# A two-part transformer kernel's attention stage: where its small products stand, and which banks they use

## The edit

The second layer's product y is made and read in four quarters (one in step 13, one in 14, two in 15) where there were two halves (steps 14 and 15). Three of the maxima's transposes (nm) move to the middle of a step, behind the weighted sum. The MLP's first products (g) use the ring of four banks, still read by ScalarE. The rings' positions count on over the batches. The other small products, and the statistics of both layer norms, stand in other steps. No arithmetic is added or left out.

```diff
--- before.py
+++ after.py
@@ -1017,17 +1017,20 @@
 ST_BANKS, MX_BANKS = 3, 4
 
 
+MID = {1: [("nm", 0, 1)], 9: [("nm", 0, 3)], 13: [("nm", 1, 0)]}
 SMALL = [
-    [], [("nm", 0, 1), ("ot", -1, 3)], [], [("xt", 1, 0)],
-    [("kp", 1, 0)], [("nm", 0, 2), ("qp", 1, 0)], [("ot", 0, 0)], [("v", 1, 0)],
-    [("ft", -1, 0)], [("nm", 0, 3), ("ot", 0, 1)], [("g", -1, 0)], [("g", -1, 1)],
-    [("g", -1, 2)], [("nm", 1, 0), ("g", -1, 3)], [("ot", 0, 2), ("y", -1, 0)], [("y", -1, 1)]]
-FOR_ACT = ("v", "g")
+    [("ot", -1, 3)], [("xt", 1, 0)], [("kp", 1, 0)], [],
+    [("qp", 1, 0)], [("nm", 0, 2)], [("ot", 0, 0)], [("v", 1, 0)],
+    [("ft", -1, 0), ("ot", 0, 1)], [("g", -1, 0)], [("g", -1, 1)], [("g", -1, 2)],
+    [("g", -1, 3), ("ot", 0, 2)], [("y", -1, 0)], [("y", -1, 1)], [("y", -1, 2), ("y", -1, 3)]]
+FOR_ACT = ("v",)
+STATS_NEXT = {7: (0, 1), 9: (2, 3), 11: ()}
+STATS_LAST = {3: (0, 1), 5: (2, 3), 6: ()}
 LAST_MLP = ("ft", "g", "y")
 FIRST_INPUT = ("xt", "kp", "qp", "v")
 BY_BOTH = ("xt",)
 BY_POOL = ("kp", "qp", "ft")
-IN_ACT = FOR_ACT + BY_BOTH + BY_POOL + ("nm",)
+IN_ACT = ("v", "g", "nm") + BY_BOTH + BY_POOL
 
 
 def ahead_of(k):
@@ -1038,8 +1041,11 @@
 ST_RING, MX_RING = [], []
 for _k, _small in enumerate(SMALL):
     _rel, _s = ahead_of(_k)
-    ST_RING += [("st", 0, _k * HG + _j) for _j in range(HG)] + [one for one in _small if one[0] in FOR_ACT]
-    MX_RING += [("mx", _rel, _s * HG + _j) for _j in range(HG)] + [one for one in _small if one[0] not in FOR_ACT]
+    for _half, _more in ((0, MID.get(_k, [])), (2, _small)):
+        ST_RING += [("st", 0, _k * HG + _half + _j) for _j in range(2)]
+        MX_RING += [("mx", _rel, _s * HG + _half + _j) for _j in range(2)]
+        for _one in _more:
+            (ST_RING if _one[0] in FOR_ACT else MX_RING).append(_one)
 ST_PLACE = {one: _p for _p, one in enumerate(ST_RING)}
 MX_PLACE = {one: _p for _p, one in enumerate(MX_RING)}
 
...
@@ -1166,10 +1172,16 @@
 
             return slice(32 * j, 32 * j + 32)
 
-        def bank_of(name, rel, n):
-            if name in FOR_ACT:
-                return ST[ST_PLACE[name, rel, n] % ST_BANKS]
-            return MX[MX_PLACE[name, rel, n] % MX_BANKS]
+        def spot(B, name, rel, n):
+
+            if name == "st" or name in FOR_ACT:
+                return B.number * len(ST_RING) + ST_PLACE[name, rel, n]
+            return B.number * len(MX_RING) + MX_PLACE[name, rel, n]
+
+        def bank_of(B, name, rel, n):
+            if name == "st" or name in FOR_ACT:
+                return ST[spot(B, name, rel, n) % ST_BANKS]
+            return MX[spot(B, name, rel, n) % MX_BANKS]
 
         def program(batch_steps):
 
...
@@ -1384,6 +1396,9 @@
                             weights_out(B + -1, GRP - 1)
                         elif j == 1 and k % T == 0:
                             weights_out(B, k // T - 1)
+                        if j == 1:
+                            for name, rel, n in MID.get(k, []):
+                                small(B, rel, name, n)
                     for name, rel, n in SMALL[k]:
                         small(B, rel, name, n)
 
...
@@ -1430,36 +1445,32 @@
                         osum[:, :, n * HG * DH:(n + 1) * HG * DH].rearrange("p t (j e) -> p t j e", j=HG),
                         o[:, :, :, 0:DH], rden[:].broadcast_to([P, T, HG, DH]), ALU.mult).then_inc(used["ot"].sem, 1)
                 elif name == "y":
-                    half = slice(2 * n, 2 * n + 2)
                     dve.wait_ge(made["y"].sem, C.at(made["y"], n + 1))
                     dve.wait_ge(xfb_ready.sem, C.at(xfb_ready, 1))
-                    if not C.first and not C.start:
+                    if n == 0 and not C.first and not C.start:
                         dve.wait_ge(stored[p].sem, C.at_own(stored[p], 0))
-                    nc.vector.scalar_tensor_tensor(out=res[p][:, half], in0=m[:, 0:2], scalar=0.5, in1=xfb[:, half],
+                    nc.vector.scalar_tensor_tensor(out=res[p][:, n], in0=m[:, n], scalar=0.5, in1=xfb[:, n],
                                                    op0=ALU.mult, op1=ALU.add).then_inc(used["y"].sem, 1)
 
             def side(B, k):
                 prv, ahead = B + -1, B + 2
-                if ahead.exists and not ahead.first and k in (13, 14, 15):
+                if ahead.exists and not ahead.first and k in STATS_NEXT:
                     p = ahead.parity
-                    if k == 13:
+                    if k == min(STATS_NEXT):
                         dve.wait_ge(loaded[p].sem, ahead.at_own(loaded[p], 16))
-                    if k < 15:
-                        if k == 13:
-                            dve.wait_ge(mv_ready["1"].sem, ahead.at(mv_ready["1"], 0))
-                        stats("1", x[p], (0, 1) if k == 13 else (2, 3))
-                    else:
+                        dve.wait_ge(mv_ready["1"].sem, ahead.at(mv_ready["1"], 0))
+                    stats("1", x[p], STATS_NEXT[k])
+                    if k == max(STATS_NEXT):
                         dve.wait_ge(rs_ready["1"].sem, ahead.at(rs_ready["1"], 0))
                         dve.wait_ge(xn_ready.sem, ahead.at(xn_ready, 0))
                         total("1")
-                if prv.mlp and k in (3, 4, 5):
-                    if k == 3:
+                if prv.mlp and k in STATS_LAST:
+                    if k == min(STATS_LAST):
                         dve.wait_ge(xf_ready.sem, prv.at(xf_ready, 1))
                         if not prv.start:
                             dve.wait_ge(mv_ready["f"].sem, prv.at(mv_ready["f"], 0))
-                    if k < 5:
-                        stats("f", xf, (0, 1) if k == 3 else (2, 3))
-                    else:
+                    stats("f", xf, STATS_LAST[k])
+                    if k == max(STATS_LAST):
                         if not prv.start:
                             dve.wait_ge(zf_ready.sem, prv.at(zf_ready, 0))
                         total("f")
...
@@ -1509,29 +1520,25 @@
                 pe.matmul(flat(bank), wl, flat(a), start=False, stop=False)
                 return pe.matmul(flat(bank), wh, flat(b), start=False, stop=True)
 
-            def wait_bank(B, ring, banks, place):
-
-                at, q = B, place
-                while not at.before:
-                    if q >= banks:
-                        q -= banks
-                    else:
-                        at, q = at + -1, max(v for v in range(len(ring)) if v % banks == place % banks)
-                    name, rel, n = ring[q]
-                    other = at + rel
-                    if other.has(name):
-                        pe.wait_ge(used[name].sem, other.at(used[name], n + 1))
+            def wait_bank(B, name, rel, n):
+
+                ring, banks = (ST_RING, ST_BANKS) if name == "st" or name in FOR_ACT else (MX_RING, MX_BANKS)
+                at = spot(B, name, rel, n) - banks
+                while at >= -len(ring):
+                    batch, place = at // len(ring), at % len(ring)
+                    last, last_rel, last_n = ring[place]
+                    other = B + (batch - B.number + last_rel)
+                    if other.has(last):
+                        pe.wait_ge(used[last].sem, other.at(used[last], last_n + 1))
                         return
+                    at -= banks
 
             def small(B, rel, name, n):
                 C = B + rel
                 if not C.has(name):
                     return
-                if name in FOR_ACT:
-                    wait_bank(B, ST_RING, ST_BANKS, ST_PLACE[name, rel, n])
-                else:
-                    wait_bank(B, MX_RING, MX_BANKS, MX_PLACE[name, rel, n])
-                m = bank_of(name, rel, n)
+                wait_bank(B, name, rel, n)
+                m = bank_of(B, name, rel, n)
                 if name in ("kp", "qp"):
                     pe.wait_ge(used["xt"].sem, C.at(used["xt"], 1))
                     r = "wk" if name == "kp" else "wq1"
@@ -1560,10 +1567,9 @@
                         mm = pe.transpose(m[:, t], oTs[n % 2][:, t], w["ident"][:])
                 elif name == "y":
                     pe.wait_ge(used["g"].sem, C.at(used["g"], FT))
-                    for t in range(2):
-                        for f in range(FT):
-                            mm = pe.matmul(m[:, t], hid[f][:, 2 * n + t], w["w2"][:, f], start=(f == 0),
-                                           stop=(f == FT - 1), skip_group_check=True)
+                    for f in range(FT):
+                        mm = pe.matmul(m[:, n], hid[f][:, n], w["w2"][:, f], start=(f == 0), stop=(f == FT - 1),
+                                       skip_group_check=True)
                 else:
                     pe.wait_ge(fl_ready.sem, C.at(fl_ready, 1))
                     mm = product(m, w["w1h"][:, n], w["w1l"][:, n], fh, fl)
@@ -1576,9 +1582,8 @@
                 g, u = k // T, k * HG + j
                 if k % T == 0 and j == 0:
                     pe.wait_ge(shift_in[g].sem, B.at(shift_in[g], 16 * T))
```

(21 more changed lines are left out.)

## The computation

```python
def _layernorm(x, axis=-1, eps=1e-05): ...           # (x - mean) / sqrt(var + eps)

def _L1_attn_ref(x, ln_scale, ln_bias, wq, wk, wv):  # 16 heads of 8
    xn = _layernorm(x, ln_scale, ln_bias)
    q, k, v = ((xn @ w).reshape(bs, sl, h, hd).transpose(0, 2, 1, 3) for w in (wq, wk, wv))
    scores = jnp.einsum('bhid,bhjd->bhij', q, k)
    probs = jax.nn.softmax(scores / jnp.sqrt(jnp.float32(HIDDEN_DIM)), axis=-1)
    out = jnp.einsum('bhij,bhjd->bhid', probs, v)
    return out.transpose(0, 2, 1, 3).reshape(bs, sl, -1) + xn

def _L1_ffn_ref(x, w1, b1, w2, b2):                  # 128 -> 512 -> 128
    h = jax.nn.relu(jnp.einsum('bsd,dw->bsw', x, w1) + b1)
    return jnp.einsum('bsw,wd->bsd', h, w2) + b2

# x: (16, 512, 128) float32
x = x + 0.5 * _L0_ffn_ref(_layernorm(x, axis=-1), ...)   # mixture of experts    (front)
x = x + _L0_attn_ref(_layernorm(x, axis=-1), ...)        # linear attention      (front)
x = x + 0.5 * _L0_ffn_ref(_layernorm(x, axis=-1), ...)   # mixture of experts    (front)
x = x + 0.5 * _L1_ffn_ref(_layernorm(x, axis=-1), ...)   # MLP                   (front)
x = x + _L1_attn_ref(_layernorm(x, axis=-1), ...)        # softmax attention     (back)
x = x + 0.5 * _L1_ffn_ref(_layernorm(x, axis=-1), ...)   # MLP                   (back)
return x
```

## Where the time went without the edit

| | |
|---|---|
| median of three runs | 2044.38 us |
| the profiled execution, its own time | 2047.08 us |
| its span in the trace | 2045.0 us |
| PE busy over the span | 1926.4 us (94%) |
| DVE busy | 1538.4 us (75%) |
| ACT busy | 1170.9 us (57%) |
| POOL busy | 670.2 us (33%) |
| PE, DVE, ACT busy in 1400 to 1500 us (in the back) | 97.44, 87.19, 80.24 us |
| granted TensorE clock in that stretch | 1.00 |

### One profiled run, no edit

How to read it: one execution, slowest core, us unless ns; L and a number is a source line. 1 busy time by engine, 2 the same in 40 slices (tenths; PEclk the granted TensorE clock), 3 DMA queues, 4 the chain that set the end, 5 groups by cost and what they waited for, 6 DMA issues and landing times. The chain is left out here.

```text
span 2045.0 us, 34433 instructions
## 1 busy us (share of the span) xinstructions
PE 1926.4 (94%) x12468; PEld 1330.6 (65%) x12468; DVE 1538.4 (75%) x3854; ACT 1170.9 (57%) x2210; POOL 670.2 (33%) x766
## 2 busy tenths in 40 slices
PE   3999999999999999999999899999999999999997
PEld 2888888888888888888888634444444444444434
DVE  5766776767676776677666788888888888888881
ACT  2444444444444444444444268878778888877874
POOL 2423433343333432343323133333333333333311
PEclk9999999999999999999999879999999999999998
DMA  3000000000000000000100222222222222222210
GB/s 128 7 11 1 11 11 11 11 1 12 11 12 1 12 11 11 1 12 11 37 6 1 72 78 84 84 83 80 79 84 84 84 84 84 84 82 73 75 43 11
DMA packets 49992, 85.81 MB, mean 42 GB/s; under 512 B 6752, under 2 KB 11104, under 8 KB 49760
## 3 DMA queue, kind: packets, MB, share of 16 engines
q1 hardware_dynamic: 47920, 81.85, 12.6%
q10 hardware_dynamic: 1904, 1.78, 0.3%
HBM read 49.26 MB, written 34.87 MB: 41 GB/s over the span
## 5 line engine op out<-in xcount | busy, mean ns | idle before, releaser
L1479 DVE TENSOR_REDUCE b_nm<-b_MX 128x1 f32<-128x512 f32 x1024 | 650.6, 684 | 90.6 <-PE b_MX L1594 81.9
L1371 ACT ACTIVATE b_pr<-b_ST 128x512 f32<-128x512 f32 x1024 | 550.4, 601 | 156.9 <-PE b_ST L1581 155.0
L514 ACT ACTIVATE s<-G 128x512 f32<-128x512 f32 x306 | 182.7, 597 | 350.8 <-PE G L834 348.0
L839 PE MATMUL Y<-w_wd,h 128*128 128x128 f32 x2448 | 329.1, 277 | 17.5 <-DVE h L677 16.2
L668 DVE TENSOR_TENSOR su<-U,s 128x512 f32<-128x512 f32 x272 | 187.1, 688 | 191.8 <-PE U L834 112.8
L839 PEld LDWEIGHTS Y<-w_wd,h 128*128 128x128 f32 x2448 | 305.7, 192 | 33.3 <-DVE h L677 24.0
L1594 PE MATMUL b_MX<-b_kt,b_qt 32*128 32x512 f32 x768 | 260.1, 501 | 6.6 <-DVE b_nm L1479 3.6
L1581 PEld LDWEIGHTS b_ST<-b_qt,b_kt 32*128 32x128 f32 x768 | 94.6, 182 | 228.1 <-ACT b_pr L1371 122.0
L1581 PE MATMUL b_ST<-b_qt,b_kt 32*128 32x512 f32 x768 | 233.7, 496 | 2.6 <-ACT b_pr L1371 1.4
L677 DVE TENSOR_TENSOR h<-C,su 128x512 f32<-128x512 f32 x272 | 188.1, 691 | 9.3
L832 PE MATMUL G<-xh,w_wgh 128*128 128x512 f32 x306 | 145.4, 475 | 0.0
(11 more groups left out here) (295 smaller groups left out, 3676.9 us busy)
## 6 DMA issues: line engine op xcount, KB each, us to landing
b_kt<-staging SPq DMA_DIRECT2D x48, 256.0 KB, 3.3
b_qt<-staging SPq DMA_DIRECT2D x48, 256.0 KB, 3.5
staging<-e_khi SPq DMA_DIRECT2D x32, 256.0 KB, 2.9
staging<-e_qhi SPq DMA_DIRECT2D x32, 256.0 KB, 3.1
xin<-in_x SPq DMA_DIRECT2D x17, 256.0 KB, 2.8
mid<-xo SPq DMA_DIRECT2D x16, 256.0 KB, 2.0
staging<-e_klo SPq DMA_DIRECT2D x16, 256.0 KB, 3.0
staging<-e_qlo SPq DMA_DIRECT2D x16, 256.0 KB, 3.0
```

Source lines behind the costliest of these rows:

```text
L514: nc.scalar.activation(sbuf_s[n % 2][:], G[n % 2][:], ACT.Silu).then_inc(act_done.sem, 1)
L839: mm = pe.matmul(bank[:, t], hid[:, t], wd, start=(first and t == 0), stop=True, skip_group_check=True)
L1371: nc.scalar.activation(pr[k % 2][:, j], bank[:].rearrange("p a b -> p (a b)"), ACT.Exp, scale=SM_SCALE).then_inc(used["st"].sem, 1)
L1479: nc.vector.tensor_reduce(nm[g % 2][:, c:c + 1], bank[:].rearrange("p a b -> p (a b)"), AX.X, ALU.max).then_inc(used["mx"].sem, 1)
```

## A guess before measuring

The loop between TensorE and ScalarE was taken to bound a step, with no engine full. Gains of 15 us (y), 7 (waits) and 3 (placements), less about 1 for VectorE's reads, gave -24: 2020 us, between 1999 and 2042.

## Measured

Run time went down by 2.5%.

The changed kernel takes 1994.1 us (median of four runs, 1993.29 to 1994.67) beside 2045.65 us for the kernel before: a ratio of 0.9746, 95% interval 0.9729 to 0.9762.

What follows compares the result with a forecast made beforehand.

Steps and rivals of the forecast that it cites:

- the rings: Rings of banks running on over batches: should end most of 6.0 us behind y's read; half of 12.9 with transfer counted.
- the other placements: Maxima's rows moved to mid-step and no product in step 3: put at 3 us gained.
- the transfer: Staged strips, a step earlier through earlier key and query products: should end 6.9 us of waits; half counted.
- the loop of exponentials and weighted sum: TensorE and ScalarE in the back: weighted sum waits for the fourth exponential, next third score behind it; bare step 2.76 us.
- the strongest way to a slower kernel: MLP's products holding VectorE's ring banks, mid-step transposes awaiting a maximum: 0.3 us in 7 steps a batch, 34 us; slower 0.11.
- The step of 3.09 us: Step with an MLP first-layer product and a transpose of maxima, 1540.88 to 1543.97: 0.3 us over a bare step shows.
- y in quarters: Four pieces in steps 13, 14 and 15, less output transposes' cost in step 8: 0.95 us a batch, 15 us gained.
- the forecast of 3.1: Steps 13 and 14: each, holding one piece of y, was to take about 3.1 us.
- the 8.68 us of the two old steps: Two steps with half of y each, 4.25 and 4.43 us: to become one of about 4.35 and two at about 3.1.
- The step that the prediction took to hold only the maxima's rows: Step whose place a step with a piece of y takes: 3.09 us subtracted in the count of 1.24 us gained.
- step 8 with its second product: Output transposes sharing step 8 with another product: a cost of 0.3 us a batch.

## Review

### Why the prediction was wrong

The direction was right: 0.80 was given to faster. The size was not: 2020 us with a range from 1999 to 2042, and 1994.1 measured. The gain is 51.5 us, the forecast 24. No single part makes it; the main cause of the outcome is that small products of TensorE stood, or held a bank, ahead of a step's weighted sum, and the change takes several of them out of the way: a batch went from 52.23 to 48.82 us. The prediction's sum gave the bank of the MLP's products nothing, and had the rings (3 us) and the other placements with the transfer (6.5 us) at under half of what they measured.

**What bounds a step.** The prediction said that the loop of exponentials and weighted sum bounds it, and that no engine is full. The traces agree: the largest waits of TensorE's weight loads in the back, in total, are those of its scores for ScalarE behind the exponentials. The rows of the kernel before (1200 to 1980 us) and after (1200 to 1930 us) give the total in us, how often, and the longest:

```profile
PEld b_ST L1581 <- ACT b_pr L1371: 190.1, 290, 1.2
PEld b_ST L1586 <- ACT b_pr L1383: 163.6, 284, 0.8
```

And VectorE's busy time over the span is nearly the same (1538.4 and 1540.8 us), while its share of 1400 to 1500 us rose from 87.19% to 93.65%. The steps with a half of y are the exception: there TensorE's own 2.05 us for the product stands in the step. The Trainium skill says in "Perfetto Trace Analysis", Optimization Strategy, that consistent bubbles on the engine that should be saturated can mean too few buffers. VectorE's idle time ahead of the maxima fell from 81.0 to 39.2 us with three and four banks as before, so here it was not the number of banks: which product had which bank, and where it stood, was enough.

**Which ring holds the MLP's first products.** The prediction counted no gain for this and named it, with the transposes of maxima in mid-step, as the strongest way to a slower kernel, at 34 us. That is the step that failed worst, in sign. In the ring of three, each such product made the next step's second score wait for the fourth exponential's read, and the weighted sum, which waits for nothing later than that same read, stood behind the score: 0.43 us from that score's start to the sum's. Added to the old kernel with rings that run on, the move to the ring of four gained 12.5 us (2037.7 to 2025.18); undone in the new kernel it cost 9.2 (1994.1 to 2003.27). The step of 3.09 us was read from the trace of before and taken for the price of the products. Two other steps of 3.09 us hold one MLP product and nothing else, and fell to 2.77: there 0.32 us was the price of its bank. The step that the prediction read holds a transpose of maxima too, and grew from 3.10 to 3.33 with the move alone, since both then stand in one ring; the change puts the two in different steps. Nor was ScalarE's reading from the ring of four new, as the maxima's rows, the keys and the queries were already read that way. The Trainium skill says in "Perfetto Trace Analysis", Matmuls, that independent matmul groups "should rotate through different PSUM banks". All kernels here rotate, so no run tests that; the two moves show that the order of the rotation counts.

**The rings that run on.** The prediction gave half of the 6.0 us of waits behind y's read, 3 us. With this part alone the kernel took 2037.7 us for 2046.02, 8.3 us less (6 to 14 by the interval), 0.58 us a batch in step 15. The wait was 0.40 us each time, but it stood right in front of the weighted sum, so it was on the path in full; halving it was wrong. The other 0.18 us of the step's loss does not show in the row of waits.

**y in quarters.** The prediction took 0.95 us a batch, 15 us, for y together with the attention output's transposes that moved to step 8. With y alone put back into halves the new kernel took 2002.37 us for 1994.1, 8.3 more, 0.61 a batch. The quarters went into steps of 3.17 and 2.95 us, near the forecast of 3.1, but part of the 8.68 us of the two old steps was not y's: 0.58 was the ring's restart and some 0.39 the attention output's transposes in the same step, for a step with a half takes 3.85 in the new kernel. The step that the prediction took to hold only the maxima's rows also held an MLP product, which moved to step 12 and lengthened it by 0.14 (3.19 to 3.33); and step 8 with its second product went from a median of 2.77 to 3.33, 0.56 and not 0.3. So this term was too large where the two before were too small.

**The other placements and the transfer.** The prediction put 3 us to the placements and about 3.5 to the transfer of the strips. With only the products of steps 0 to 5 put back, the new kernel took 2008.14 us, 14.0 more: this is the largest single term, and the two terms of the prediction together are under half of it, with no row read for the placements. 0.81 us a batch comes back in steps 0 to 5, 0.09 in the step of the transfer. With the three transposes of maxima out of mid-step, 2000.67 us, 6.6 more (one of the three is also in the 14.0). One reading fits these lengths: TensorE would wait for the exponentials anyway, so one small product at a step's end costs 0 to 0.4 us over the 2.76 of a bare step (the values' product, the largest apart from y, 0.6), while a second one in the same step is paid nearly in full and takes a second bank of the ring. Beside an MLP product the attention output's transposes cost 0.56 us (2.77 to 3.33), for 0.60 us of TensorE's busy time.

**The sum.** Rings 8.3, g 12.5, placements of steps 0 to 5 14.0, y 8.3, are 43.1 us of 51.5, the first two measured by adding to the kernel before and the last two by undoing in the kernel after; with g measured by undoing too it is 39.8. The mid-step transposes of steps 9 and 13 add 0.32 us a batch, some 5 us. Such parts need not add up: y in quarters and g in the ring of four also bring that ring to 84 entries, a multiple of 4, which should by itself end the loss that the running on ends; no run has the one without the other. Not isolated are the attention output's moves to steps 8 and 12, the earlier statistics, and most of what ended the stalls behind transfers: the 0.59 us a batch by which means exceed medians before the change. That excess was 0.37 with the running rings alone, 0.41 with g moved too, and 0.05 in the new kernel with the products of steps 0 to 5, and with them the strips, as late as before. So the earlier strips were not what ended most of it; what was stays open.

### What to carry to other kernels

In a software pipeline with one in-order engine, look at what stands directly ahead of the instruction that closes the loop, and write down for each such instruction which read frees its bank: an entry of another kind in a ring shifts that by one place for all that follow, and a ring whose length is no multiple of its banks does so where it begins anew. Price a small product from a step that holds it alone and from one that shares, and put one in each step. The price of a bank hides in the busy time of the steps, so compare step lengths over a batch, not rows of waits.

### What the runs showed of the hardware

One stall was followed by a lower clock, and another as long was not. In the kernel before, step 7 or 8 was 0.5 to 1.7 us longer than its median in seven of the 13 batches. In each of them TensorE waited for a transfer, five times for the strips and twice for the maxima's rows. The longest such wait, in step 8 of one batch, is this row of the timeline:

```profile
1526.90 0.50 PE L1594 MATMUL b_MX<-e_kt,e_qt 32*128 32x512 f32 x1 [1.49 <-DMA e_qt<-staging]
```

and the busy times by stretch (columns as above) of the time ahead of it, of the stall, and of the time behind it are

```profile
1516.00:1523.00 7.00, 6.99 (x56) 3.51 (x60) 5.75 (x11) 5.79 (x13) 4.55 (x5) 1.00 0.67 188
1523.00:1528.00 5.00, 3.51 (x28) 1.20 (x28) 3.14 (x5) 4.62 (x10) 1.32 (x2) 1.00 0.61 198
1528.00:1530.00 2.00, 2.00 (x13) 1.04 (x9) 1.74 (x4) 1.12 (x4) 1.18 (x1) 0.65 0.00 0
1530.00:1532.40 2.40, 2.40 (x13) 0.77 (x12) 2.02 (x5) 1.26 (x4) 0.00 (x0) 0.58 0.01 2
1532.40:1544.00 11.60, 11.60 (x77) 4.70 (x73) 9.63 (x17) 10.00 (x20) 0.00 (x0) 1.00 0.14 47
```

The granted clock was 1.00 in all of the stall's window, then 0.65 and 0.58 for 4.4 us (a mixture of the two levels, 2.4 and 1.2 GHz), then 1.00 again. The step of the stall took 4.43 us and the two behind it 3.71 and 3.55, for medians of 2.77, 3.33 and 3.09: 1.66 us by the stall, and 0.84 more at the lower clock.

That the stall brought the clock down is what the order of events suggests, and it isn't shown. Behind the other six stalls of this trace the clock stayed at 1.00. So it did in the kernel with the rings alone, behind a stall that was slightly longer:

```profile
1830.59 0.50 PE L1594 MATMUL b_MX<-e_kt,e_qt 32*128 32x512 f32 x1 [1.57 <-DMA e_qt<-staging]
```

TensorE was busy for 3.43 of the 5 us from 1826 to 1831 us there, for 3.51 of 5 in the window above, and the clock was 1.00 from 1826 to 1836 us. After the change no such wait is left in the stretch, and the clock shows 1.00 in each 100 us from 1300 to 1900 us.
